# Negated maxima to GpSimd, transposes into the score banks with ScalarE copies, outputs divided on GpSimd

### What is the reference?

```python
# attention A (causal by multiplying: masked scores are 0 and stay in the softmax)
scores = jnp.einsum('bthd,bshd->bhts', q, k) * mask
out = softmax(scores / T ** 0.5) @ v
...
# attention B (not causal): difference of two score maps
out = softmax(attn1 - lam * attn2) @ v
...
# attention C (causal, -inf): per-head scores plus one rotary term for all heads
scores = (ac + ar[:, None]) / scale
out = softmax(jnp.where(mask, -jnp.inf, scores)) @ v
```

### What does the change do?

"mtr" and "otr" leave the ring of the max steps; each takes one bank of the ring of three score banks, in order with the scores, and ScalarE copies it to SBUF (`MR`, and the finished transposes in place over `OS`). The negation and the split of the maxima run as three GpSimd instructions. The addition of the masked part (layer A) and the multiplication with the reciprocal run on GpSimd, reading SBUF; VectorE keeps the reduction, the reciprocal and "suf". The table of maxima `MP` is doubled, and its memset is gone. A new step "rec" comes 0.9 units after "otr". The count `taken` of score-bank releases replaces `exp_done`. Cut to its core:

```diff
-MTR_AFTER, SUF_DUE, OTR_DUE = 1.4, 0.25, 3.5
+MTR_AFTER, SUF_DUE, OTR_DUE, REC_DUE = 1.4, 0.25, 3.5, 4.4
...
             due.append((self.last[n] + OTR_DUE, ("otr", n)))
+            due.append((self.last[n] + REC_DUE, ("rec", n)))
...
-            if step[0] in ("ar", "max", "mtr", "suf", "otr"):
+            if step[0] in ("ar", "max", "suf"):
                 self.ring[step] = len(self.ring) + 1
+            if step[0] in ("score", "mtr", "otr"):
+                self.at[step] = self.n_taken
+                self.n_taken += 2 if step[0] == "score" else 1
...
 # GpSimd
+                    if step[0] == "neg":
+                        n = step[1]
+                        pool.wait_ge(L.max_done, n + 1)
+                        if n > 0:
+                            pool.wait_ge(L.score_ready, L.at["mtr", n - 1] + 1)
+                        link_own(g_.tensor_scalar(NEG[:], MX[:, n % 2], -1.0, None, ALU.mult))
+                        link_own(g_.tensor_copy(NM[:, :, 0].bitcast(F32R), NEG[:]))
+                        g_.tensor_tensor(NM[:, :, 1], NEG[:], NM[:, :, 0], ALU.subtract).then_inc(L.neg_ready, 1)
+                    if step[0] == "otr" and L.zeros:
+                        n = step[1]
+                        pool.wait_ge(L.taken, L.at[step] + 1)
+                        pool.wait_ge(L.slot_free, L.ring["suf", n])
+                        if n > 0:
+                            pool.wait_ge(L.out_done, n)
+                        g_.tensor_tensor(RES, OT4, SUF, ALU.add).then_inc(L.later_added, 1)
+                    if step[0] == "rec":
...
+                        pool.wait_ge(L.rz_ready, n + 1)
+                        g_.tensor_tensor(dst, src[:, :, :, 0:DH], RZ[:].unsqueeze(3).to_broadcast([P, BPC, HG, DH]),
+                                         ALU.mult).then_inc(L.out_done, 1)
...
 # TensorE
+                    if step in L.at:
+                        e = L.at[step]
+                        last = e + (step[0] == "score")
+                        if last >= RING2:
+                            pe.wait_ge(L.taken, last - RING2 + 1)
                     if step[0] == "mtr":
                         pe.wait_ge(L.neg_ready, step[1] + 1)
-                        dst = bank(slot)[0:PARTS * HG * BPC, 0:P]
-                        nc.tensor.transpose(dst, NM[:].rearrange("p j i n -> p (j i n)"), IDF[:]).then_inc(L.slot_ready, 1)
+                        dst = bank(4 + e % RING2)[0:PARTS * HG * BPC, 0:P]
+                        nc.tensor.transpose(dst, NM[:].rearrange("p j i n -> p (j i n)"), IDF[:]).then_inc(L.score_ready, 1)
...
                     if step[0] == "otr":
                         pe.wait_ge(L.out_saved, step[1] + 1)
                         for i in range(BPC):
-                            ins = nc.tensor.transpose(bank(slot, P, i * P), OS[:, i * P:(i + 1) * P], IDF[:])
-                        ins.then_inc(L.slot_ready, 1)
+                            ins = nc.tensor.transpose(bank(4 + e % RING2, P, i * P), OS[:, i * P:(i + 1) * P], IDF[:])
+                        ins.then_inc(L.score_ready, 1)
...
 # ScalarE
+                    if step[0] == "mtr":
+                        e, rows = L.at[step], PARTS * HG * BPC
+                        act.wait_ge(L.score_ready, e + 1)
+                        if step[1] > 0:
+                            act.wait_ge(L.max_rows_in, step[1] * ROW_DMAS)
+                        sc.copy(MR[0:rows, :], bank(4 + e % RING2)[0:rows, 0:P]).then_inc(L.taken, 1)
+                    if step[0] == "otr":
+                        e = L.at[step]
+                        act.wait_ge(L.score_ready, e + 1)
+                        src = bank(4 + e % RING2).rearrange("p (b j d) -> p b j d", b=BPC, j=HG)
+                        sc.copy(OT4, src[:, :, :, 0:VW]).then_inc(L.taken, 1)
...
 # VectorE
-                        clink(v.reduce_max(mx, MP[:, 0:pieces].rearrange("p i j b -> p j b i"), AX.X))
-                        clink(v.tensor_scalar(NM[:, :, 0].bitcast(F32R), mx, -1.0, None, ALU.mult))
-                        v.scalar_tensor_tensor(out=NM[:, :, 1], in0=mx, scalar=-1.0, in1=NM[:, :, 0],
-                                               op0=ALU.mult, op1=ALU.subtract).then_inc(L.neg_ready, 1)
-                    if step[0] == "mtr":
...
-                        v.tensor_copy(MR[0:rows, :], bank(slot)[0:rows, 0:P]).then_inc(L.slot_free, 1)
+                        v.reduce_max(MX[:, n % 2], MP[:, n % 2, 0:pieces].rearrange("p i j b -> p j b i"), AX.X).then_inc(L.max_done, 1)
+                    if step[0] == "rec":
...
+                        v.reciprocal(RZ[:].unsqueeze(3), src[:, :, :, DH:VW]).then_inc(L.rz_ready, 1)
...
-                    if step[0] == "otr":
...
-                            clink(v.tensor_tensor(RES, src[:, :, :, 0:VW], SUF, ALU.add))
-                            src = RES
-                        clink(v.reciprocal(RZ[:].unsqueeze(3), src[:, :, :, DH:VW]))
-                        ins = v.tensor_tensor(dst, src[:, :, :, 0:DH], RZ[:].unsqueeze(3).to_broadcast([P, BPC, HG, DH]), ALU.mult)
-                        ins.then_inc(L.slot_free, 1)
```

More of the change, by code:

```diff
@@ L122, in __init__ @@
         self.score_ready = s("score_ready")
-        self.exp_done = s("exp_done")
+        self.taken = s("taken")
         self.weight_done = s("weight_done")
@@ L128, in __init__ @@
         self.suffix_ready = s("suffix_ready")
+        self.out_done = s("out_done")
+        self.max_done, self.later_added, self.rz_ready = s("max_done"), s("later_added"), s("rz_ready")
         self.chain = s("chain")
@@ L166, in plan @@
             if self.zeros:
-                due.append((self.last[n] - SUF_DUE, ("suf", n)))
+                due.append((max(self.last[n] - SUF_DUE, self.last[n - 1] + REC_DUE + 0.01 if n > 0 else 0), ("suf", n)))
             due.append((self.last[n] + OTR_DUE, ("otr", n)))
+            due.append((self.last[n] + REC_DUE, ("rec", n)))
         due = [step for _, step in sorted(due, key=lambda x: x[0])], [at for at, _ in sorted(due, key=lambda x: x[0])]
@@ L185, in plan @@
         self.steps += due[0][at:]
-        self.ring = {}
+        self.ring, self.at, self.n_taken = {}, {}, 0
         for step in self.steps:
-            if step[0] in ("ar", "max", "mtr", "suf", "otr"):
+            if step[0] in ("ar", "max", "suf"):
                 self.ring[step] = len(self.ring) + 1
+            if step[0] in ("score", "mtr", "otr"):
+                self.at[step] = self.n_taken
+                self.n_taken += 2 if step[0] == "score" else 1
 def build(nc, a, out):
@@ L225, in build @@
         OS = sb("OS", [P, CH])
+        NEG = sb("NEG", [P, HG, BPC])
+        OT4 = OS[:, 0:BPC * HG * VW].rearrange("p (b j d) -> p b j d", b=BPC, j=HG)
         IDF = sb("IDF", [P, P])
@@ L228, in build @@
         LATER = sb("LATER", [P, P])
-        MP = sb("MP", [P, NC, HG, BPC])
+        MP = sb("MP", [P, 2, NC, HG, BPC])
         MX = sb("MX", [P, 2, HG, BPC])
@@ L486, in max_rows @@
             def max_rows(L, n):
-                sp.wait_ge(L.slot_free, L.ring["mtr", n])
+                sp.wait_ge(L.taken, L.at["mtr", n] + 1)
                 settled("sp", sp)
@@ L531, in attention @@
                         if n > 0 and L.q_after[m] == n - 1:
-                            sp.wait_ge(L.score_ready, HG * (L.last[n - 1] + 1))
+                            sp.wait_ge(L.score_ready, L.at["score", L.last[n - 1], 1] + 2)
                             settled("sp", sp)
@@ L549, in _ @@
                     if kind == "A":
-                        sp.wait_ge(L0.slot_free, len(L0.ring))
+                        sp.wait_ge(L0.out_done, len(L0.cells))
                         for dst, src in ((W2["q"], km(a["L1b_q"])), (W2["o"], km(a["L1b_o"])), (WN, km(a["hyp_w"])),
@@ L643, in attention @@
                 chain = Count()
[L644 to L652, removed]
+                own = Count()
@@ new lines, in link_own @@
+                def link_own(ins):
+                    ins.then_inc(L.chain, 1)
+                    pool.wait_ge(L.chain, own.next())
+                for step in L.steps:
+                    if step[0] == "score":
+                        _, u, r = step
+                        n, sb_, off = L.units[u]
+                        if L.zeros and u == L.first[n] and r == 0 and n % NG == 0:
+                            later_sums(n // NG, chain)
+                        if L.diagonal(u):
+                            for j in (2 * r, 2 * r + 1):
+                                tile = PT[:, u % SETS, j, off:off + P]
+                                pool.wait_ge(L.taken, L.at[step] + j % 2 + 1)
+                                g_.affine_select(out=tile, in_=tile, compare_op=ALU.is_ge, fill=0.0, base=0,
+                                                 pattern=[[1, P]], channel_multiplier=-1).then_inc(L.mask_done, 1)
+                    if step[0] == "neg":
[14 more added lines that the diff above has]
+                    if step[0] == "rec":
```

(54 more changed lines are left out.)

### Where does the old version spend its time?

How to read it: one execution, slowest core, us unless ns; L and a number is a source line. 1 busy time by engine, 2 the same in 40 slices (tenths; PEclk the granted TensorE clock), 3 DMA queues, 4 the chain that set the end, 5 groups by cost and what they waited for, 6 DMA issues and landing times.

```text
span 2807.8 us, 46301 instructions
## 1 busy us (share of the span) xinstructions
PE 2563.4 (91%) x17992; PEld 1279.5 (46%) x17992; DVE 1900.0 (68%) x4253; ACT 1307.3 (47%) x2582; POOL 170.0 (6%) x559
## 2 busy tenths in 40 slices
PE   7699999999999999699999999976889999999995
PEld 5344444435655565244444444343344445444444
DVE  5666768744445444899999999748647677566608
ACT  2244556672111111188888888840024444444551
POOL 0321111100000000000000000000011101000000
PEclk9566868889999999599999999998759999999998
DMA  8410000000000003500000000002711000000000
GB/s 247 103 30 13 13 7 7 7 1 19 1 1 0 16 1 126 109 7 13 13 7 13 13 8 7 2 16 74 217 53 32 13 9 13 7 2 7 2 31 31
DMA packets 61404, 90.54 MB, mean 32 GB/s; under 512 B 13440, under 2 KB 25984, under 8 KB 61056
## 3 DMA queue, kind: packets, MB, share of 16 engines
q1 hardware_dynamic: 61184, 87.57, 11.4%
HBM read 54.76 MB, written 31.46 MB: 31 GB/s over the span
## 4 chain that ended last, share of the span: by engine, by line
PE 55%; DVE 32%; SPq 4%; DMA 4%; issue 2%; ACT 2%; DVEq 0%; POOL 0%; ACTq 0%
DVE MP L1240 20%; PE PS L908 12%; PE PS L697 11%; PE PS L842 8%; PE PS L879 7%; PE PS L890 6%; PE PS L799 4%; PE PS L888 2%; SPq L468 2%; DVE JUNK L1237 2%; DVE WC L1237 2%; PE PS L863 1%; ACT PF L1008 1%; SPq L479 1%; DVE ST L1069 1%
## 5 line engine op out<-in xcount | busy, mean ns | idle before, releaser
L1008 ACT ACTIVATE PF<-PS 128x512 f32<-128x512 f32 (+3 forms) x2304 | 1169.3, 560 | 810.2 <-PE PS L890 398.1
L1240 DVE TENSOR_REDUCE MP<-PS 128x2 f32<-128x1024 f32 x704 | 852.4, 1224 | 86.6 <-PE PS L842 82.0
L908 PE MATMUL PS<-PF,VX 128*32 128x256 f32 (+3 forms) x9216 | 727.4, 395 | 0.1
L842 PE MATMUL PS<-KFR,QRR 48*128 48x512 f32 (+3 forms) x1920 | 493.3, 519 | 76.5 <-DVE MP L1240 30.6
L879 PE MATMUL PS<-QRR,KFR 50*128 50x512 f32 (+3 forms) x1920 | 413.1, 427 | 19.7 <-DMA QRR<-MR 9.8
L842 PEld LDWEIGHTS PS<-KFR,QRR 48*128 48x128 f32 x1920 | 193.8, 202 | 433.2 <-issue 240.2
L908 PEld LDWEIGHTS PS<-PF,VX 128*32 128x32 f32 x9216 | 194.0, 112 | 350.6 <-issue 253.9
L651 POOL TENSOR_SCALAR_AFFINE_SELECT PF<-PF 128x128 f32<-128x128 f32 x512 | 145.9, 293 | 2177.9 <-ACT PF L1008 2171.6
L879 PEld LDWEIGHTS PS<-QRR,KFR 50*128 50x128 f32 x1920 | 195.7, 200 | 94.8 <-ACT PF L1008 65.2
L697 PE MATMUL PS<-HT,WA 128*128 128x512 f32 x512 | 221.1, 592 | 0.0
L890 PE MATMUL PS<-WAR 128*128 128x512 f32 (+3 forms) x640 | 220.4, 427 | 0.0
(11 more groups left out here) (138 smaller groups left out, 2213.8 us busy)
## 6 DMA issues: line engine op xcount, KB each, us to landing
KFR<-parts_a_k SPq DMA_DIRECT2D x96, 64.0 KB, 3.2
KFR<-parts_b_k SPq DMA_DIRECT2D x96, 64.0 KB, 3.6
KFR<-parts_c_k SPq DMA_DIRECT2D x96, 64.0 KB, 3.1
QRR<-parts_a_q SPq DMA_DIRECT2D x78, 64.0 KB, 2.3
QRR<-parts_b_q SPq DMA_DIRECT2D x78, 64.0 KB, 2.3
QRR<-parts_c_q SPq DMA_DIRECT2D x78, 64.0 KB, 2.3
parts_a_q<-PF SPq DMA_DIRECT2D x8, 512.0 KB, 3.6
parts_a_k<-PF SPq DMA_DIRECT2D x8, 512.0 KB, 3.7
```

The source lines that it names most:

```text
L842: ins = mm(bank(slot + h, w), Q[rows, t0:t0 + P], KS[rows, o:o + w], start=True, stop=True)
L908: ins = mm(PS[32 * j:32 * j + 2 * DH, 7 * CH + t0:7 * CH + t0 + size], VX[:, v0:v0 + 2 * DH], PT[:, u % SETS, j, t0:t0 + size], start=firs ...
L1008: sc.activation(PT[:, u % SETS, j, off:CH], bank(4 + e % RING2, CH - off), ACT.Exp).then_inc(L.exp_done, 1)
L1240: ins = v.reduce_max(dst, src, AX.X)
```

### How fast was the old version?

| what | before |
|---|---|
| time, median of 2 (lowest to highest) | 2818.85 us (2811.24 to 2826.46) |
| the profiled execution's own time | 2809.84 us |
| its span | 2807.8 us |
| TensorE busy, weight loads apart | 2563.4 us (91%) |
| VectorE busy | 1900.0 us (68%) |
| ScalarE busy | 1307.3 us (47%) |
| GpSimd busy | 170.0 us (6%) |
| TensorE's mean granted clock | 0.908 of full |

### What happened to the run time?

Change in run time: -1.9%.

| kernel | time, median (lowest to highest) | runs |
|---|---|---|
| before | 2812.15 us (2790.26 to 2827.3) | 10 |
| after | 2754.92 us (2740.26 to 2774.73) | 11 |

The ratio of after to before is 0.9806, with a 95% interval from 0.977 to 0.9841: the change made the kernel 57.2 us faster.

A forecast was written before the change was run, and what follows sets the result against it. VectorE and TensorE were taken as level in layer B, TensorE as leading in A and C. Gains of 17 to 21 us (B) and some 9 (A, C), less some 5, gave about -23: 2795 us, range 2765 to 2832.

The forecast's parts named there:

- the sum: Whole kernel: gains in layers B, A and C less the cost of the maxima's longer way, about -23 us.
- 17 to 21 us in layer B from 1.06 us less VectorE work a cell: Layer B, 16 cells: less VectorE work lets 1.1 to 1.3 us a cell come out, 17 to 21 us.
- the two handoffs of the ring: Layer B, each cell: two handoffs of the max ring fall away beside 1.06 us of VectorE work; no size given.
- Half of TensorE's waits on VectorE given back, some 9 us in layers A and C together: Layer C: half of about 9 us of waits at max products and output transposes; as much in A.
- Some 5 us back on the longer way of the maxima: Before the next cell's first score: maxima pass three GpSimd instructions and ScalarE's queue, costing some 5 us.
- The slower kernel of 2885 us: All 48 cells: TensorE stops 2 us each for GpSimd's maxima, 96 us less the gain; slower by over 2%: 0.08.
- The negation and the product moved to GpSimd: Each cell of B: VectorE loses two negating instructions (0.181 and 0.183 us) and the division's product (0.425 us).

### Why was the prediction wrong?

The main cause of the gain is that the transposes of the maxima and of the outputs left the two-slot ring of the max products. With them in the ring and everything else as in the kernel after, it takes 2807.61 us, against 2754.92 us without: 53 of the 57 us. Most of it came as TensorE clock in layer A, which went from 567 us at a granted clock of 0.75 to 527 us at 0.81 with the same 4164 matmuls: it stood at half clock for 271 us before and for 198 us after.

- **The step that failed: the sum had no term for the granted clock.** It counted removed instructions and waits, and left layer A at the clock that it had. Over all runs the mean clock rose from 0.904 to 0.915, 1.3%, and time multiplied by clock fell from 2542 to 2523 us, 0.8%. The second part, about 21 us at these clocks, is what the sum of -23 us spoke of, and that the two come so close is in part luck, as the terms below show; the first, about 35 us, was missing. The profile before had shown where to look: layer A ran at 0.75 of the clock while TensorE was busy 92% of it.
- **What stood before the falls of the clock** was mostly short waits. At the transposes of layer A TensorE waited 20 times, 11.1 us in all, for VectorE to free a slot, and six of the ten falls of the clock there between 105 and 590 us came within 5 us behind such a wait for the maxima; in one place three waits of 1.89 us in all were followed by a granted clock of 0.50 and V products of 1.08 us in place of 0.64. In the kernel after these waits for a slot are gone. With the transposes moved in layer A only, the kernel took 2774.07 us and its clock rose to 0.913, against 0.903 with them moved nowhere.
- **17 to 21 us in layer B from 1.06 us less VectorE work a cell: the size was off, and the work was not what counted most.** The period of a cell fell from 42.07 to 41.38 us, 0.69 us or 11 us in all, and TensorE became the bound, busy 49.56 of 50 us. With the transposes moved and the negation and the product left on VectorE the period was 41.26 us, as short as with all of the change; with that work moved to GpSimd and the transposes left in the ring it was 41.67. So the two handoffs of the ring, which the prediction named beside the work without a price, are enough for all of this gain, and the moved work by itself makes 0.40 us of it. In the profiled pair the whole layer gained only 0.8 us, because its first 80 us got 0.50 of the clock in place of 0.59.
- **Half of TensorE's waits on VectorE given back, some 9 us in layers A and C together: too small.** Layer C alone gained 14.7 us and layer A 40.1. At full clock (length times granted clock) C gained some 7 us and A nothing; the rest is again clock.
- **Some 5 us back on the longer way of the maxima: near what was seen.** TensorE's waits for the rows that the maxima are sent into grew from 9.8 to 13.4 us over the whole kernel in the profiled pair, nearly all of it at layer A's first cell (7.1 to 11.0 us). The slower kernel of 2885 us, with such a stop in every cell, did not happen: GpSimd's three instructions take 0.67 us against 0.36 on VectorE, but TensorE waited for them twice in three layers, 0.8 us in all.
- **The negation and the product moved to GpSimd were credited by themselves, and that was wrong too.** With the transposes left in the ring the move to GpSimd made no difference to the kernel's time (2807.61 us, ratio 1.0029, interval 0.9978 to 1.008). With the transposes moved it is worth 24 us more: 2778.72 us without it, 2754.92 with it. There TensorE's waits at the max products of layer A fell from 24.8 to 13.7 us. That these waits carry the 24 us is argued from the traces of one run each; it was not tested by itself.

That short waits bring the clock down is read from where the falls stand, and is not shown by a run that changed the clock alone. In its favour, 52 of the 66 falls between 105 and 590 us in the eight profiles come within 5 us behind the end of a wait of TensorE, whereas only 27 to 38% of all the time at full clock there does. Against a simple rule, like waits also passed without a fall: two in a row of 0.73 and 0.85 us in the kernel before, and, when the transposes of the maxima alone were put back in the ring, all six waits at them that came at full clock. Nor are the falls fewer in every faster kernel (ten before, eight after, eleven with only the transposes moved). What keeps the clock at half longer when both transposes are in the ring stays open.

### What carries over to other kernels?

Read the granted clock of a stretch beside its busy share: here a layer in which TensorE was 92% busy at 0.75 of its clock got 40 us shorter with no less work. A step that borrows a slot of a short ring can stop the engine that fills the ring, even if it is tiny (here 20 stops, 11.1 us in layer A); look for a ring whose consumer has slack. Where single runs differ by 3% through the clock, compare time multiplied by clock as well, and more than one profile of each kernel.

### What did the runs show of the hardware that was not expected?

- The same program on one core went from 2768.52 us (clock 0.928) to 2855.51 us (clock 0.885) over 50 runs of the kernel before, taken on two chips: by and large, the longer the run, the lower its granted clock.
- Waits of 0.40, 0.64 and 0.85 us within 2.7 us were followed by half clock, although TensorE worked in between; waits of 0.73 and 0.85 us within 2 us, in the same layer, were not.
- Between 105 and 590 us of the kernel before TensorE never stood idle for more than 0.85 us at a time, and its clock still fell to half ten times.
- Small GpSimd instructions on SBUF were cheap here, by the profile: 0.20 to 0.25 us for 128x16, 0.62 us for 128x256, where VectorE took 0.18 and 0.43 us.
